# Two graph layers of a fused network: rows read in place, a bias moved, the last split on ACT and DVE

## The edit

TensorE's `mix1` reads `XS` itself, and the copy `fetch` is gone. The bias of layer 2 is added by DVE to the result of `prod2`, ahead of the second mixing (`gs`), as the plain vector `bg1` spread over the partitions; a DMA loads it in an earlier stage, in which the product `B1` is no longer made. ACT writes the high part from PSUM with the relu in it, and DVE makes the low part from the same PSUM bank; POOL keeps only the spread of the logs. TensorE's and the others' delays and orders in the pipeline change, and the loop over tiles is written out (`straight=NT`).

```diff
@@ -289,7 +289,7 @@
         Wg0s = sb("Wg0s", [P, P])
         Wg1s = sb("Wg1s", [P, P])
         B0 = sb("B0", [P, P])
-        B1 = sb("B1", [P, P])
+        bg1_all = sb("bg1_all", [P, P])
         WQV = sb("WQV", [P, 2 * P])
         WQV_hi, WQV_lo = sb("WQV_hi", [P, 2 * P], F32R), sb("WQV_lo", [P, 2 * P], F32R)
         WoT = sb("WoT", [P, P])
@@ -519,6 +519,7 @@
                         sp.dma_start(Wg0s[:, :], Wg0).then_inc(w_in, 16)
                         sp.dma_start(Wg1s[:, :], Wg1).then_inc(w_in, 16)
                         sp.dma_start(bias3_all[:, :], bias3.rearrange("(o e) -> o e", o=1).broadcast_to([P, P])).then_inc(w_in, 16)
+                        sp.dma_start(bg1_all[:, :], bg1.rearrange("(o e) -> o e", o=1).broadcast_to([P, P])).then_inc(w_in, 16)
 
                     def load(t, s, j, at):
                         if late(t):
@@ -602,7 +603,7 @@
 
                     pe.wait_ge(perm_ok, 1)
                     pe.wait_ge(part_used, N_PARTS)
-                    pe.wait_ge(w_in, 64)
+                    pe.wait_ge(w_in, 80)
                     for i in range(2):
                         for c in range(EC):
                             pe.matmul(pLW[0][:, NE * i:NE * i + NE], spread[:, i, c, :], perm[:, c, :],
@@ -653,8 +654,7 @@
                             dve.tensor_copy(WQV[:, :], bank[:, 2 * P:4 * P]).then_inc(part_used, 1)
                         elif part == 1:
                             dve.tensor_copy(WoT[:, :], bank[:, 0:P])
-                            dve.tensor_scalar(B0[:, :], bank[:, P:2 * P], vec[:, V_BG0:V_BG0 + 1], None, ALU.mult)
-                            dve.tensor_scalar(B1[:, :], bank[:, P:2 * P], vec[:, V_BG1:V_BG1 + 1], None, ALU.mult).then_inc(part_used, 1)
+                            dve.tensor_scalar(B0[:, :], bank[:, P:2 * P], vec[:, V_BG0:V_BG0 + 1], None, ALU.mult).then_inc(part_used, 1)
                         else:
                             dve.wait_ge(lw_hi, part - 1)
                             dve.tensor_tensor(WT_lo[:, part - 2, :], bank[:, :], WT_hi[:, part - 2, :].bitcast(F32),
@@ -952,45 +952,36 @@
                 logs = sc.sb("logs", [P, EC])
                 log_spread = sc.sb("log_spread", [P, EC, P])
                 picked_ok, log_ok, spread_ok, logrow_ps, pool_chain = (sc.sem(n) for n in ("picked_ok", "log_ok", "spread_ok", "logrow_ps", "pool_chain_d"))
-                xc = sc.sb("xc", [P, 2, TB, P])
                 ag = sc.sb("ag", [P, 2, TC])
                 h1p = sc.sb("h1p", [P, 2, TB, P])
                 h1 = sc.sb("h1", [P, 2, TB, P])
                 gs = sc.sb("gs", [P, 2, TB, P])
-                h2p = sc.sb("h2p", [P, 2, TB, P])
-                h2 = sc.sb("h2", [P, 2, TB, P])
                 pAg = [sc.ps(f"pAg{i}") for i in range(2)]
                 pH1 = [sc.ps(f"pH1{i}") for i in range(2)]
                 pG = [sc.ps(f"pG{i}") for i in range(2)]
                 pH2 = [sc.ps(f"pH2{i}") for i in range(2)]
-                c_done, a_done, ag_done, g0_done, h1p_done, h1_done, g1_done, gs_done, m2_done, h2p_done, hi_done, h2_done, lo_done = (
-                    sc.sem(n) for n in ("c_done", "a_done", "ag_done", "g0_done", "h1p_done", "h1_done", "g1_done", "gs_done",
-                                        "m2_done", "h2p_done", "hi_done_d", "h2_done", "lo_done_d"))
+                a_done, ag_done, g0_done, h1p_done, h1_done, g1_done, gs_done, m2_done, hi_done, lo_done = (
+                    sc.sem(n) for n in ("a_done", "ag_done", "g0_done", "h1p_done", "h1_done", "g1_done", "gs_done", "m2_done", "hi_done_d", "lo_done_d"))
+
+                def in_time(bank):
+                    return bank[:, :].rearrange("p (b t) -> p t b", b=TB)
+
                 with nc.Block() as block:
                     @block.gpsimd
                     def _(pool):
-                        def low(t, s, j, at):
-                            pool.wait_ge(h2_done, t + 1)
-                            pool.wait_ge(hi_done, t + 1)
-                            pool.tensor_tensor(tile_in(H_lo, at), h2[:, s, :, :].rearrange("p b t -> p t b"), tile_in(H_hi, at).bitcast(F32), ALU.subtract).then_inc(lo_done, 1)
-
                         link = Chain(pool, pool_chain)
-
-                        def spread_logs():
-                            pool.wait_ge(log_ok, 1)
-                            for c in range(EC):
-                                link(pool.tensor_scalar(log_spread[:, c, :], ones[:, :], logs[:, c:c + 1], None, ALU.mult))
-                            pool.engine_nop().then_inc(spread_ok, 1)
-                        pipeline(pool, NT, [(5, low), (0, at_tiles({4: spread_logs}))])
+                        pool.wait_ge(log_ok, 1)
+                        for c in range(EC):
+                            link(pool.tensor_scalar(log_spread[:, c, :], ones[:, :], logs[:, c:c + 1], None, ALU.mult))
+                        pool.engine_nop().then_inc(spread_ok, 1)
 
                     @block.tensor
                     def _(pe):
                         def mix1(t, s, j, at):
-                            pe.wait_ge(c_done, t + 1)
                             if late(t):
                                 pe.wait_ge(ag_done, t - 1)
                             for b in range(TB):
-                                ins = pe.matmul(pAg[s][:, P * b:P * b + P], xc[:, s, b, :], adjT[:, :], start=True, stop=True)
+                                ins = pe.matmul(pAg[s][:, P * b:P * b + P], XS[:, TB * t + b, :], adjT[:, :], start=True, stop=True)
                             ins.then_inc(a_done, 1)
 
                         def prod1(t, s, j, at):
@@ -1010,11 +1001,11 @@
                         def mix2(t, s, j, at):
                             pe.wait_ge(gs_done, t + 1)
                             if late(t):
-                                pe.wait_ge(h2p_done, t - 1)
+                                pe.wait_ge(lo_done, t - 1)
                             for b in range(TB):
                                 ins = pe.matmul(pH2[s][:, P * b:P * b + P], gs[:, s, b, :], adjT[:, :], start=True, stop=True)
                             ins.then_inc(m2_done, 1)
-                        pipeline(pe, NT, [(1, mix1), (2, prod1), (3, prod2), (4, mix2)])
+                        pipeline(pe, NT, [(2, prod1), (0, mix1), (3, prod2), (4, mix2)], straight=NT)
 
                         pe.wait_ge(spread_ok, 1)
                         pe.wait_ge(ag_done, NT)
@@ -1036,31 +1027,17 @@
                                 act.wait_ge(g1_done, t - 1)
                             act.activation(h1[:, s, :, :], h1p[:, s, :, :], ACT.Relu).then_inc(h1_done, 1)
 
-                        def c2(t, s, j, at):
-                            act.wait_ge(g1_done, t + 1)
-                            if late(t):
-                                act.wait_ge(m2_done, t - 1)
-                            act.copy(gs[:, s, :, :], pG[s][:, :].rearrange("p (b d) -> p b d", b=TB)).then_inc(gs_done, 1)
-
-                        def r2(t, s, j, at):
-                            act.wait_ge(h2p_done, t + 1)
-                            if late(t):
-                                act.wait_ge(lo_done, t - 1)
-                            act.activation(h2[:, s, :, :], h2p[:, s, :, :], ACT.Relu).then_inc(h2_done, 1)
+                        def high(t, s, j, at):
+                            act.wait_ge(m2_done, t + 1)
+                            act.activation(tile_in(H_hi, at), in_time(pH2[s]), ACT.Relu).then_inc(hi_done, 1)
 
                         def log_picked():
                             act.wait_ge(picked_ok, 1)
                             act.activation(logs[:, :], picked[:, :], ACT.Ln, bias=log_eps[:, 0:1]).then_inc(log_ok, 1)
-                        pipeline(act, NT, [(1, c1), (2, r1), (3, c2), (4, r2), (0, at_tiles({3: log_picked}))])
+                        pipeline(act, NT, [(1, c1), (5, high), (2, r1), (0, at_tiles({3: log_picked}))], straight=NT)
 
                     @block.vector
                     def _(dve):
-                        def fetch(t, s, j, at):
-
-                            if late(t):
-                                dve.wait_ge(a_done, t - 1)
-                            dve.tensor_copy(xc[:, s, :, :], XS[:, ds(t * TB, TB), :]).then_inc(c_done, 1)
-
                         def a1(t, s, j, at):
                             dve.wait_ge(g0_done, t + 1)
                             if late(t):
@@ -1069,17 +1046,20 @@
                                               B0[:, :].unsqueeze(1).broadcast_to([P, TB, P]), ALU.add).then_inc(h1p_done, 1)
 
                         def a2(t, s, j, at):
-                            dve.wait_ge(m2_done, t + 1)
-                            if late(t):
-                                dve.wait_ge(h2_done, t - 1)
-                            dve.tensor_tensor(h2p[:, s, :, :], pH2[s][:, :].rearrange("p (b d) -> p b d", b=TB),
```

(15 more changed lines are left out.)

## The computation

```python
h = relu(einsum('ts,bsh->bth', adj, x @ Wg0 + bg0))
h = relu(einsum('ts,bsh->bth', adj, h @ Wg1 + bg1))
```

## Baseline

| | before |
|---|---|
| median of 3 runs | 702.54 us |
| the profiled execution, its own time | 700.5 us |
| its span in the profile | 698.8 us |
| mean granted TensorE clock | 0.962 |
| PE busy, share of the span | 631.0 us, 90% |
| DVE / ACT / POOL busy | 525.1 / 493.1 / 273.1 us |
| first and last start of the graph layers' matmuls by `mix1` | 192.3 and 242.3 us |

### Profiler output for the unedited kernel

The page is one execution under the profiler, slowest core; times in us unless marked ns, Lnnn a source line. Parts: engine busy times, 40 slices in busy tenths (PEclk is TensorE's granted clock), DMA queues, the critical chain, the costliest instruction groups (busy, mean ns, idle before and its releaser), DMA issues. The chain is left out here.

```text
span 698.8 us, 12402 instructions
## 1 busy us (share of the span) xinstructions
PE 631.0 (90%) x3662; PEld 528.9 (76%) x3662; DVE 525.1 (75%) x1421; ACT 493.1 (71%) x1005; POOL 273.1 (39%) x303
## 2 busy tenths in 40 slices
PE   7997949999699978989989999999957999979994
PEld 5783439999688866767779998887736777759893
DVE  4985866888546647867878888777648898847896
ACT  3785836998766658777777776665537999925666
POOL 5024227899524434344443333232244655300000
PEclk9998979999999999999999999999986999999998
DMA  5531011111000000000000000000000000001122
GB/s 152 156 109 30 0 41 52 47 45 31 0 1 1 0 1 1 0 0 0 0 1 1 1 2 1 0 1 1 0 0 1 4 5 3 12 11 31 58 65 91
DMA packets 32634, 16.76 MB, mean 24 GB/s; under 512 B 1948, under 2 KB 32584, under 8 KB 32584
## 3 DMA queue, kind: packets, MB, share of 16 engines
q1 hardware_dynamic: 31528, 15.63, 7.7%
q10 hardware_dynamic: 1056, 0.52, 0.3%
HBM read 11.69 MB, written 4.46 MB: 23 GB/s over the span
## 5 line engine op out<-in xcount | busy, mean ns | idle before, releaser
L1231 ACT ACTIVATE G<-pG,lstm_b 128x512 f32<-128x512 f32 (+1 forms) x252 | 155.7, 635 | 66.3 <-PE pG L1220 56.6
L1220 PE MATMUL pG<-H_hi,WT_hi 128*128 128x512 f32 (+2 forms) x252 | 95.9, 381 | 14.8 <-POOL H_lo L1292 9.1
L1220 PE MATMUL pG<-H_hi,WT_lo 128*128 128x512 f32 (+2 forms) x252 | 95.4, 378 | 0.0
L1220 PE MATMUL pG<-H_lo,WT_hi 128*128 128x512 f32 (+2 forms) x252 | 95.0, 377 | 0.0
L1292 POOL TENSOR_TENSOR H_lo<-G,H_hi 128x512 f32 (+2 forms) x36 | 49.5, 1374 | 90.2 <-DVE H_hi L1261 90.2
L1295 POOL TENSOR_TENSOR S_lo<-G,S_hi 128x512 fp32r<-128x512 f32 (+1 forms) x36 | 45.5, 1263 | 80.8 <-DVE S_hi L1263 80.8
L1220 PEld LDWEIGHTS pG<-H_hi,WT_hi 128*128 128x128 f32 x252 | 48.2, 191 | 25.8 <-issue 13.0
L1258 DVE TENSOR_TENSOR G<-G 128x512 f32<-128x512 f32 (+1 forms) x72 | 45.1, 626 | 20.1 <-ACT G L1237 19.4
L132 DVE BATCH_NORM_STATS2 n_st<-z 128x6 f32<-128x128 f32 x256 | 55.8, 281 | 2.2
L1220 PEld LDWEIGHTS pG<-H_hi,WT_lo 128*128 128x128 f32 x252 | 48.0, 191 | 8.5
L1220 PEld LDWEIGHTS pG<-H_lo,WT_hi 128*128 128x128 f32 x252 | 48.2, 191 | 7.7
(11 more groups left out here) (237 smaller groups left out, 1677.6 us busy)
## 6 DMA issues: line engine op xcount, KB each, us to landing
xs_c<-in_x_dram SPq DMA_DIRECT2D x16, 256.0 KB, 2.8
out_dram<-os_ SPq DMA_DIRECT2D x16, 256.0 KB, 2.3
xs_a<-in_x_dram SPq DMA_DIRECT2D x14, 256.0 KB, 3.4
Wn<-in_L_gnn_Wih_dram SPq DMA_DIRECT2D x4, 256.0 KB, 3.3
Wn<-in_L_gnn_Whh_dram SPq DMA_DIRECT2D x3, 256.0 KB, 3.0
xs_a<-in_x_dram ACTq DMA_DIRECT2D x2, 256.0 KB, 3.9
score_rows<-sT SPq DMA_DIRECT2D x16, 16.0 KB, 1.4
eT<-score_rows SPq DMA_DIRECT2D x2, 128.0 KB, 2.1
```

The costliest lines, as they stand in the source:

```text
L1220: ins = pe.matmul(cols(pG[ts.slot][g], ts), w, h, start=(i == 0), stop=(i == len(parts) - 1))
L1231: act.activation(cols(G[:, ts.slot, g, :], ts), cols(pG[ts.slot][g], ts), ACT.Tanh if g == G_ else ACT.Sigmoid, bias=lstm_b[:, 4 * ts.pi + ...
```

## Expected

TensorE was taken to bound the graph layers' steady part, so only the stage's ends counted: head 0.5 plus tail 2.1 us saved gave 699.9 us. Another 0.5 us for the clock gave 699.4 us, range 696.8 to 702.4.

## Timing with the edit

Change in run time: -0.43%.

| | before | after |
|---|---|---|
| median of 12 runs | 702.0 us (700.01 to 703.52) | 698.95 us (696.42 to 700.33) |
| ratio of the two | | 0.9957, 95% interval 0.9943 to 0.9971 |
| the profiled execution, its own time | 700.5 us | 698.06 us |
| its span in the profile | 698.8 us | 696.3 us |
| DVE / ACT / POOL busy | 525.1 / 493.1 / 273.1 us | 518.8 / 485.0 / 248.2 us |

The kernel is 3.05 us faster, 0.43%, clear of the measurement's uncertainty. The three engines that the change relieves lost 6.3, 8.1 and 24.9 us of work, 39 us in all, for those 3 us.

What follows compares the result with a forecast made beforehand.

Steps and rivals of the forecast that it cites:

- The bound: Steady part of the graph layers: TensorE, busy 15.00 of 15 us, keeps its matmuls, so relieving other engines buys nothing.
- The head: Start of the graph layers: reading rows in place lets TensorE begin where DVE's copy began, saving 0.5 us.
- The tail: End of the graph layers: one ACT pass, one DVE pass and the log copy replace the old chain, saving 2.1 us.
- The clock: Start of the next stage, the LSTM: shorter TensorE idle time means a smaller clock drop, adding 0.5 us saved.
- The strongest way to the other side: Graph layers' steady part: DVE's low part 3.6 times slower reading PSUM across, costing 6.4 us, near 706 us; slower: chance 0.10.

## Looking back

### Why the prediction held, and the terms that it had wrong

The forecast was 699.4 us (696.8 to 702.4), most likely within 0.5% of before. Measured were 698.95 us against 702.0, 0.43% faster. The main cause of the measured outcome is the tail of the graph layers: behind the last mixing, the last tile now passes one ACT and one DVE pass out of PSUM, in place of a bias addition of 0.68 us, DVE's high part of 1.47 us (twice its usual 0.72, beside POOL's low part of the tile before) with ACT's relu next to it, and a POOL pass of 1.48 us. From the log matmuls, TensorE's last work in the stage, to the first LSTM matmul it takes 2.16 us in place of 4.70. With the low part put back on POOL that tail grew by 1.49 us, TensorE started the LSTM at the lower clock, and the kernel's time could no longer be told from that of before (ratio 0.9997, 0.9983 to 1.001). One time speaks less clearly: with DVE's copy of the rows put back the tail kept its 2.23 us and the stage grew by only 0.83 us, yet the ratio was 0.9984 in place of 0.9957. Where the rest of that went is open.

- **The bound: TensorE in the steady part, so that relieving DVE, ACT and POOL buys nothing there.** Right. In a 15 us stretch of the steady part TensorE was busy 15.00 us with 114 matmuls, before and after; 39 us of other engines' work went, and from the first mixing to the log matmuls the stage took 58.80 us after (251.99 less 193.19) and 58.64 before (250.90 less 192.26).
- **The head: 0.5 us.** Right at its place, 0.49 us. Some 0.16 us came back by the log matmuls (58.80 us from the first mixing, before 58.64), as the lower clock lasted about 3.4 us into the mixing and before about 3.0. With the rows in place alone TensorE began 0.51 us sooner and lost it all to a longer stay at that clock; the time could not be told from before's (0.9995).
- **The tail: 2.1 us.** Somewhat small; it was 2.54. From the end of the last mixing to the end of the log copy 2.1 us were put; it took 1.69 (252.16 to 253.85). Most of the difference is in the handovers, 0.06 us and not 0.3; the two new passes took 0.60 and 0.69 us, not 0.65 and 0.75, and the log copy added 0.34 us and not 0.4.
- **The clock: 0.5 us, added in one clause.** The mechanism was right, and the term came without a working. In the traces of before and after, the first high part in the LSTM came 7.40 us (262.97 less 255.57) and 5.86 us (259.98 less 254.12) after the first weights: 1.54 us. Sixteen matmuls that nobody reads, put into the wait of the old tail, with nothing else changed, gave the same 5.86 us and a median 0.95 us lower. A part is given back, since the clock then falls in a later wait: in these two traces 0.63 us is left at the last LSTM matmul. That pair is no typical one. The kernel before ran at a mean granted clock of 0.9577 over 31 executions and at 0.962 in its trace; after the change it was 0.9605 over 12. The difference of 0.0028 over some 700 us is 2.0 us of TensorE time, an estimate and an upper bound, since TensorE is not the bound everywhere.
- **What the sum left out: the load of the bias row.** This is the step that failed. The prediction took the change as one that acts in one stage alone, yet the diff also issues a DMA in the first stage, in front of a tile load that TensorE waits for. That wait was 2.54 us; without the load the same kernel took 696.98 us, 1.97 us less. The stage ahead ended 1.42 us later in the trace after than in that of before; over three traces with the load and four without it the difference was 1.5 us.
- **The strongest way to the other side: PSUM read across the tile 3.6 times as slow.** It did not come about. ACT's pass took 0.60 us and DVE's 0.69, hardly longer than straight passes out of PSUM in the same stage (ACT's copy 0.57, DVE's bias addition 0.69).

So it was luck that the total of 3.1 us came so close to 3.05: a load that cost 1.5 to 2 us stood in no term, the tail gave 0.4 us more than forecast, and the clock, by the many executions, probably more as well. How much the clock gives in a typical execution stays open.

The Trainium skill, in "TensorE: Matmul & The Clock Gate" (Part 1, What's actually happening), says that the throttled state is the default and activity releases it. The traces agree: after an idle 4.10 us the granted clock fell to the lower level within the first LSTM matmuls (0.70 over their first 3 us, 0.73 over the next) and was back at 1.00 in the third 3 us of their work; after 0.62 and 1.55 us idle it was 1.00 from the start. The length of the wait alone does not tell: after the change it fell at 264.9 (0.80 over the 3 us from 263.12, 0.63 over the next), behind a later wait of 2.19 us.

### What to carry to other kernels

Where one engine is saturated in the steady part, look at the last tile's chain to the next stage's first instruction, count the passes in it and put the slow engine's pass elsewhere; the load taken off the other engines bought nothing by itself here. Price that engine's idle time twice: its own length, and what the matmuls behind it lose at the lower clock, here 1.5 us at first. A few matmuls whose result nobody reads can move that loss to a later place, and here they left a median 0.95 us lower. Read the whole diff for DMAs: a small load in an early stage, placed just ahead of one that is waited for, cost 1.5 to 2 us where the whole change gained 3.05.

### What the runs showed of the hardware that was not expected

- The clock fell after the work had begun again: in the kernel before TensorE was idle for 4.10 us, its first LSTM matmuls took about 0.4 us as at full clock, and only those from 256.89 on took 0.63. With the low part back on POOL it had fallen ahead of the work, behind 3.04 us idle, and the second matmul already took 0.63.
- A row of 512 bytes spread over 128 partitions (64 KB) landed after 3.2 to 3.5 us alone (four traces); two behind each other landed after 3.8 to 4.6 and 4.7 to 5.5 us (three traces), and the 256 KB load behind them kept TensorE waiting for 1.53 to 2.54 us.
- ACT's and DVE's passes out of PSUM that read across the tile and write four elements at a time were hardly slower than straight ones: 0.60 us against 0.57 on ACT, and 0.69 us as well on DVE, for 128x512.
- DVE's pass from SBUF to SBUF that makes the high part took 1.47 us, in place of a median of 0.72, in the one tile in which it lay for 1.0 us beside POOL's subtraction; the same tile took 1.47 and 1.50 us in two other traces.
